# Value products of two attention steps run in one visit for every two steps, in a fused four-layer kernel on one core

## The chip, the core and the metric

The kernel runs on 1 core of one Trainium2 chip. The time is the device time of one execution in microseconds (us). Before the change three runs gave 1140.97, 1133.32 and 1127.84 us, median 1133.32. All arithmetic is float32 (some matmul operands are float32r, a few masks bf16).

## The reference, cut to what matters

The input has 2 batches of 1024 rows of 512 numbers. Four layers follow each other, each with a layer norm and a residual: a sigmoid attention with 4 heads, a routed feed-forward, a softmax attention with 32 heads that share one key and one value head of width 16, and the feed-forward again. The change touches the softmax attention only:

```python
scores = jnp.einsum('bqhd,bkd->bhqk', q, k) * scale          # 32 query heads, one key head
scores = jnp.where(causal, scores + alibi, NEG_INF)
probs = jax.nn.softmax(scores, axis=-1)
attn = jnp.einsum('bhqk,bkd->bqhd', probs, v).reshape(B, S, H)
return attn @ Wo
```

## The kernel before, in words

One function, `plan()`, writes the order of the whole kernel as a list of events. Each engine's program then walks the same list and emits its own part of every event, so the list is the order of each engine's queue. There is no planner with costs; the order is written by hand and by `softmax_events()`.

Most events are **units**. A unit is one piece of TensorE work that fills one of three PSUM pairs (`pair`, 128 x 1024 words each) and that ScalarE or VectorE then takes out. Unit number k uses pair k mod 3, and `room(u)` makes TensorE wait until unit k-3 has been taken:

```python
if u["k"] >= NPAIR:
    eng.wait_ge(*took_at(units[u["k"] - NPAIR]))
```

The softmax attention of a batch is made of 72 **steps**, numbered here 0 to 71: for each of 8 query tiles `qt` of 128 rows, for each of 2 halves of the heads, one step for each key tile `kt` up to `qt`. A step has

- two `exp` units (line 960, on the diagonal also 965 and 969): scores of 8 heads each, transposed; ScalarE takes them with an exponential of 128 x 1024 into one of 6 buffers `pb` (line 793);
- up to three `max` units (line 938, on the diagonal also 942 and 944): scores of a later query tile, of which VectorE takes the row maximum (line 1184). They have 128, 256, 384 or 512 key columns for each of two heads. After the 16 or 32 `max` units of a tile comes an `mt` unit (line 952), whose result goes by DMA into the query stack `qs`;
- the **value product** `pv` of an earlier step (line 838): it is no unit, uses the `pb` buffers of its two `exp` units, and sums into one of two PSUM banks `aux`. It waits for the first exponential of its step ahead of its first half and for the second ahead of its second half.

Within a step the order is `GROUP_ORDER`: exp, max, pv, exp, max, and then what is left of the step's `max` units. `pv` is that of the step two earlier (`LAG` = 2). Below, E1 and E2 are a step's exp units, Ma, Mb and Mc its max units. Steps 53 to 71 have no max unit, nor have 27 and 39 to 41.

When a half is complete (kt = qt), ScalarE copies its `aux` bank out (line 723, waiting for the product), and `put_off()` places what follows by counting products: `ot` (transpose, line 976, taken by VectorE at 1202 and 1207) after the next product, and for the second half `tt` (line 981) after the second and `wo` (line 986, eight matmuls) after the third.

`plan()` also hangs a list `tail` on the products: from the 53rd product of a batch on, each product is followed by the next entry: the norm of the next layer's first half, its `turn` (transposes, line 874), `logits` (line 890), the routing, `rT`, two `ins` (line 902) and four `outs` (lines 907 and 910), and in the first batch the next batch's first norm and `turn`, whose input is loaded by the SyncE queue after a store of the same rows of `x`.

Of the kernel before, what the change touches and what calls it, by code (L numbers as in the profile page):

```python
# [51 lines left out]
LAG = 2  # L52

def plan():
# [64 lines left out]
    for b in range(B):  # L120
# [41 lines left out]
        unit("act", "v", b, 0)  # L162

        first, rest = softmax_events()

        def softmax(e):
# [57 lines left out]
def softmax_events():  # L224

    groups = [(qt, half, kt) for qt in range(NT) for half in range(2) for kt in range(qt + 1)]  # L230
    extra = [[] for _ in groups]
    at, room_left = len(groups), 0
    first = []
    for qt in reversed(range(NT)):
        start = qt * (qt + 1) - LEAD
        if at > start:
            at, room_left = start, MAX_RATE
        us = [("mt", qt)] + [("max", qt, c, g) for c in reversed(range(qt // TPC + 1)) for g in reversed(range(G))]
        for u in us:
            if room_left == 0:  # L240
                at, room_left = at - 1, MAX_RATE
            (extra[at] if at >= 0 else first).insert(0, ("unit",) + u)
            if u[0] == "max":
                room_left -= 1
    ev = []
    waiting = []
    for n, (qt, half, kt) in enumerate(groups):
        ahead = extra[n]
        waiting.append((qt, half, kt))
        exps = [("unit", "exp", qt, half, kt, gp) for gp in range(2)]  # L250
        for what in GROUP_ORDER:
            if what == "exp":
                ev.append(exps.pop(0))
            elif what == "max" and ahead:
                ev.append(ahead.pop(0))
            elif what == "pv" and len(waiting) > LAG:
                q2, h2, k2 = waiting.pop(0)
                ev.append(("pv", q2, h2, k2))
                ev += after(q2, h2, k2)
        ev += ahead  # L260
    for q2, h2, k2 in waiting:
        ev.append(("pv", q2, h2, k2))
        ev += after(q2, h2, k2)

    return first, put_off(ev)

def after(qt, half, kt):
    if kt < qt:
        return []  # L270
    return [("late", 1, ("unit", "ot", qt, half))] + ([("late", 2, ("unit", "tt", qt)), ("late", 3, ("unit", "wo", qt))] if half == 1 else [])

def put_off(ev):

    out, late = [], []
    for e in ev:
        if e[0] == "late":
            late.append([e[1], e[2]])
            continue  # L280
        out.append(e)
        if e[0] == "pv":
            for x in late:
                x[0] -= 1
            out += [x[1] for x in late if x[0] <= 0]
            late = [x for x in late if x[0] > 0]
    return out + [x[1] for x in late]
# [971 lines left out]
```

## Time and profile before

| | |
|---|---|
| runs | 1140.97, 1133.32, 1127.84 us |
| profiled execution | 1135.01 us, span 1133.3 us |
| granted TensorE clock, mean | 0.900 of full |
| busy: TensorE, VectorE, ScalarE, GpSimd | 965.4, 632.0, 454.8, 122.2 us |
| chain that ended last | TensorE 61%, VectorE 12%, ScalarE 11%, issue 11% |

Busy time is an average over stages with different limits, and an engine's busy share does not say that the engine is the limit. The chain of waits names, going back from the end, what each piece of work was released by. A timeline lists the instructions of one engine in order of time: start, duration, engine, line, operation, tiles, count merged, and in brackets the idle time before and what ended it. TensorE's matmuls overlap, so the time from one start to the next is what a piece costs there, not its duration.

### The profile page before, as it was taken

To read this page: it belongs to the slowest core of one execution; us is meant where nothing else is said; L and a number is where in the kernel's file an instruction comes from. 1 tells how busy PE (TensorE), PEld (TensorE's weight loads), DVE (VectorE), ACT (ScalarE), POOL (GpSimd) and SP (SyncE) were. 2 spreads that over 40 slices of the span, in tenths; PEclk is the share of its full clock that TensorE was granted. 3 is DMA by queue.
4 is the path that set the end of the run, shared out by engine and by line. 5 is a ranking of instruction groups with operands and counts; after the bars stand their busy time and mean duration, and the time that the engine had idled before them with its cause. 6 is when DMAs were issued, how large, how long until landed. Compare 5 with 4: busy or idle time off the path is not lost.

```text
span 1133.3 us, 15789 instructions
## 1 busy us (share of the span) xinstructions
PE 965.4 (85%) x5951; PEld 521.5 (46%) x5951; DVE 632.0 (56%) x965; ACT 454.8 (40%) x548; POOL 122.2 (11%) x165
## 2 busy tenths in 40 slices
PE   3799988898888889897868998889888888989965
PEld 2666744643433333433546674555333333334443
DVE  5534534897485858633344254458775685782223
ACT  2234122034555565565423422211455564556611
POOL 4431201100000000200505011110000000010020
PEclk9899879679999989998988998885999999998976
DMA  7000016140040000002020000633101200000101
GB/s 230 1 1 1 1 17 106 29 77 2 1 70 8 1 2 1 3 1 74 1 75 1 1 1 1 93 59 59 20 1 30 48 2 2 1 3 1 38 0 38
DMA packets 36737, 31.13 MB, mean 27 GB/s; under 512 B 9765, under 2 KB 31281, under 8 KB 36602
## 3 DMA queue, kind: packets, MB, share of 16 engines
q1 hardware_dynamic: 30464, 25.71, 11.8%
q10 hardware_dynamic: 6202, 4.42, 1.5%
q8 instruction: 52, 0.85, 0.3%
q14 instruction: 19, 0.16, 0.0%
HBM read 8.61 MB, written 4.19 MB: 11 GB/s over the span
## 4 chain that ended last, share of the span: by engine, by line
PE 61%; DVE 12%; issue 11%; ACT 11%; POOL 2%; DMA 1%; ACTq 1%; DVEq 0%; POOLq 0%
PE aux L838 12%; PE pair L960 9%; ACT pb L793 8%; PE pair L938 6%; PE pair L986 5%; PE pair L882 5%; PE pair L910 5%; PE aux L824 4%; PE pair L917 3%; DVE xn L1064 2%; PE pair L890 2%; DVE nmx L1184 2%; DVE st L1095 2%; PE pair L874 2%; PE pair L976 1%
## 5 line engine op out<-in xcount | busy, mean ns | idle before, releaser
L793 ACT ACTIVATE pb<-pair 128x1024 f32<-128x1024 f32 x288 | 288.7, 1025 | 281.9 <-PE pair L960 161.0
L1184 DVE TENSOR_REDUCE mx<-pair 128x2 f32<-128x1024 f32 (+3 forms) x256 | 249.5, 1020 | 63.9 <-PE pair L944 36.4
L938 PE MATMUL pair<-kst_all,qs 64*128 64x512 f32 (+3 forms) x768 | 179.3, 472 | 12.1 <-DVE nmx L1184 4.0
L960 PE MATMUL pair<-qs,kst_all 64*128 64x512 f32 x576 | 142.6, 510 | 33.9 <-ACT pb L793 32.0
L838 PE MATMUL aux<-pb,vb 128*32 128x512 f32 x1152 | 161.5, 633 | 0.0
L960 PEld LDWEIGHTS pair<-qs,kst_all 64*128 64x128 f32 x576 | 55.1, 196 | 139.8 <-ACT pb L793 67.4
L938 PEld LDWEIGHTS pair<-kst_all,qs 64*128 64x128 f32 x768 | 83.9, 214 | 55.0 <-DVE mx L1184 19.7
L632 POOL TENSOR_TENSOR rstd<-ve,neghalf 128x4 f32<-128x4 f32 x16 | 16.2, 1015 | 796.6 <-DVE ve L1057 796.6
L1184 DVE TENSOR_REDUCE nmx<-pair 128x2 f32<-128x256 f32 (+3 forms) x128 | 97.6, 818 | 8.0 <-PE pair L944 7.0
L874 PE MATMUL pair<-ident,xn 128*128 128x128 f32 x256 | 43.1, 326 | 38.4 <-DVE xn L1064 38.4
L882 PE MATMUL pair<-work,xnT 128*128 128x512 f32 (+1 forms) x192 | 72.5, 521 | 3.9 <-DVE work L1103 3.6
L824 PE MATMUL aux<-work 128*128 128x128 f32 x576 | 69.1, 281 | 6.4 <-issue 6.4
L910 PE MATMUL pair<-wT,h_split 128*128 128x512 f32 x256 | 72.4, 428 | 0.0
L917 PE MATMUL pair<-xnT,wqkv 128*128 128x512 f32 x128 | 68.1, 693 | 4.9 <-ACT xnT L734 4.9
L824 PEld LDWEIGHTS aux<-work 128*128 128x128 f32 x576 | 67.7, 197 | 7.9 <-issue 7.6
L942 PE MATMUL pair<-after_q,place 64*128 64x128 bf16 x512 | 68.0, 262 | 0.0
L986 PE MATMUL pair<-wo,xnT 128*128 128x512 f32 x128 | 62.6, 634 | 1.8 <-ACT xnT L781 1.8
L1064 DVE TENSOR_SCALAR xn<-x,mv,rstd 128x512 f32<-128x512 f32 x64 | 51.7, 870 | 18.7 <-POOL rstd L632 18.7
L734 ACT ACTIVATE xnT<-pair 128x1024 f32<-128x1024 f32 x28 | 28.3, 1024 | 81.8 <-PE pair L874 81.8
L874 PEld LDWEIGHTS pair<-ident,xn 128*128 128x128 f32 x256 | 35.6, 169 | 48.0 <-issue 32.3
L910 PEld LDWEIGHTS pair<-wT,h_split 128*128 128x128 f32 x256 | 48.7, 200 | 17.3 <-issue 8.1
L944 PE MATMUL pair<-after_q,place 64*128 64x64 bf16 x512 | 55.4, 213 | 0.0
(142 smaller groups left out, 943.8 us busy)
## 6 DMA issues: line engine op xcount, KB each, us to landing
qs<-qT_hi SPq DMA_DIRECT2D x128, 64.0 KB, 2.4
x<-in_L_attn_a_x_dram SPq DMA_DIRECT2D x8, 512.0 KB, 4.3
qs<-narrow SPq DMA_DIRECT2D x32, 128.0 KB, 4.2
out_dram<-x SPq DMA_DIRECT2D x8, 512.0 KB, 2.8
qs<-q_early SPq DMA_DIRECT2D x32, 64.0 KB, 2.4
qs<-h_split SPq DMA_DIRECT2D x32, 64.0 KB, 2.4
signs<-in_L_ffn_weight_dram ACTq DMA_DIRECT2D x1, 1024.0 KB, 7.2
wqkv<-in_L_attn_b_Wqkv_dram ACTq DMA_DIRECT2D x8, 128.0 KB, 5.3
```

The source lines that it names most:

```text
L793: eng.activation(pb[:, n % NPB, :, :], bank[:, :, :], ACT.Exp).then_inc(act_took, 1)
L824: mm = eng.matmul(aux[n % 2][:, lo:lo + P], aw[m % 2][:, i, lo:lo + P], va[:, i, h * P:(h + 1) * P], start=(i == 0), stop=(i == t))
L838: mm = eng.matmul(aux[half][j * QR:(j + 1) * QR, :], vb[:, kt, :], pb[:, exp_index[u["k"]] % NPB, i, :], start=(kt == 0), stop=(kt == qt), ...
L874: mm = eng.transpose(bank[:, kt // 2, at:at + P], xn[:, t, kt * P:(kt + 1) * P], ident[:, :])
L882: mm = eng.matmul(bank[:, i - i0, w:CH], xnT[:, h, i * P:(i + 1) * P], qT[:, h, c * CH + w:(c + 1) * CH], start=True, stop=True)
L910: mm = eng.matmul(bank[:, 0, :], h[:, kt, t % TPC * P:(t % TPC + 1) * P], wT[:, kt, :], start=(m == 0), stop=(m == len(parts) - 1))
L917: mm = eng.matmul(bank[:, 0, :], wqkv[:, kt, k * P:(k + 1) * P], xnT[:, kt, c * CH:(c + 1) * CH], start=(kt == 0), stop=(kt == KT - 1))
L938: mm = eng.matmul(bank[:, i, 0:w], qs[mine, qt // 2 % NQS, g, qt % 2 * P:(qt % 2 + 1) * P], kst[qt // 2][mine, c * CH:c * CH + w], start=T ...
L960: mm = eng.matmul(bank[:, i, :], kst[qt // 2][mine, kt * P:(kt + 1) * P], qs[mine, qt // 2 % NQS, g:g + GQ, qt % 2 * P:(qt % 2 + 1) * P], ...
L986: mm = eng.matmul(bank[:, 0, :], attT[:, kt * P:(kt + 1) * P], wo[:, kt, :], start=(kt == 0), stop=(kt == KT - 1))
L1064: eng.tensor_scalar(xn[:, t, :], x[:, t, :], mv[:, t, 0:1], rstd[:, t:t + 1], ALU.subtract, ALU.mult).then_inc(xn_ready, 1)
L1184: eng.tensor_reduce(o, bank[:, :, 0:w], AX.X, ALU.max, negate=True).then_inc(dve_took, 1)
```

## The change

In the loop over the steps, the place `pv` of `GROUP_ORDER` now takes `LAG` = 2 entries from the waiting list at once when it holds more than 2, and no entry otherwise:

```diff
             elif what == "pv" and len(waiting) > LAG:
-                q2, h2, k2 = waiting.pop(0)
-                ev.append(("pv", q2, h2, k2))
-                ev += after(q2, h2, k2)
+                for q2, h2, k2 in waiting[:LAG]:
+                    ev.append(("pv", q2, h2, k2))
+                    ev += after(q2, h2, k2)
+                waiting = waiting[LAG:]
```

The list reaches 3 entries at step 2, falls to 1, and is 3 again at step 4. So every even step n from 2 to 70 holds the products of steps n-2 and n-1, and the odd steps hold none; the last two products stand at the end as before. `after()` and `put_off()` are unchanged and still count products, and so does `tail`: what they place after a product stands after it, also between the two products of a visit.

## Rows read from the trace of the kernel before

**Rows 1.** Page, section 1: busy us, share of the span, instructions
```profile
PE 965.4 (85%) x5951; PEld 521.5 (46%) x5951; DVE 632.0 (56%) x965; ACT 454.8 (40%) x548; POOL 122.2 (11%) x165
```
**Rows 2.** Windows: length, busy of PE, PEld, DVE, ACT, POOL, clock, DMA share, GB/s
```profile
360.00:407.00 47.00, 41.43 (x313) 17.13 (x312) 36.10 (x41) 25.83 (x27) 0.00 (x0) 1.00 0.01 2
407.00:414.50 7.50, 6.83 (x29) 1.90 (x31) 1.05 (x4) 3.10 (x4) 0.00 (x0) 0.54 0.02 4
440.00:462.00 22.00, 18.99 (x172) 8.01 (x172) 20.65 (x20) 11.76 (x12) 0.00 (x0) 1.00 0.01 2
```
**Rows 3.** Chain of waits in order of time, 446 to 450 us: start, us, what
```profile
446.68 0.99 PE aux L838 x8
447.68 0.45 PE pair L960 x2
448.14 1.03 ACT pb L793
449.22 0.50 PE pair L960 x2
```
**Rows 4.** Timeline, TensorE, two steps with unmasked max units of 512 columns
```profile
373.71 1.06 PE L838 MATMUL aux<-pb,vb 128*32 128x512 f32 x8
374.70 0.50 PE L960 MATMUL pair<-qs,kst_all 64*128 64x512 f32 x2
375.04 1.00 PE L938 MATMUL pair<-kst_all,qs 64*128 64x512 f32 x4
...
376.76 0.50 PE L938 MATMUL pair<-kst_all,qs 64*128 64x512 f32 x2
377.19 1.06 PE L838 MATMUL aux<-pb,vb 128*32 128x512 f32 x8
```
**Rows 5.** Timeline, TensorE and VectorE: a max unit and its taking; three masked ones
```profile
416.72 0.40 PE L938 MATMUL pair<-kst_all,qs 64*128 64x512 f32 x2
...
417.16 1.23 DVE L1184 TENSOR_REDUCE mx<-pair 128x2 f32<-128x1024 f32 x1 [8.48 <-PE pair L938]
...
452.16 3.49 DVE L1184 TENSOR_REDUCE mx<-pair 128x2 f32<-128x1024 f32 x3 [0.19 <-PE pair L944]
```
**Rows 6.** Timeline, TensorE, a step with masked max units of 512 columns
```profile
449.76 0.50 PE L938 MATMUL pair<-kst_all,qs 64*128 64x512 f32 x2
...
450.29 1.07 PE L838 MATMUL aux<-pb,vb 128*32 128x512 f32 x8
...
451.62 0.40 PE L938 MATMUL pair<-kst_all,qs 64*128 64x512 f32 x2
...
452.02 0.50 PE L938 MATMUL pair<-kst_all,qs 64*128 64x512 f32 x2
...
453.97 1.06 PE L838 MATMUL aux<-pb,vb 128*32 128x512 f32 x8
```
**Rows 7.** Timeline, TensorE, a step with masked max units of 128 columns
```profile
297.89 0.50 PE L960 MATMUL pair<-qs,kst_all 64*128 64x512 f32 x2
...
299.51 0.50 PE L960 MATMUL pair<-qs,kst_all 64*128 64x512 f32 x2 [0.72 <-ACT pb L793]
...
300.10 1.06 PE L838 MATMUL aux<-pb,vb 128*32 128x512 f32 x8
```
**Rows 8.** Timeline, TensorE, one value product's first four matmuls, where the window cuts it
```profile
399.68 0.64 PE L838 MATMUL aux<-pb,vb 128*32 128x512 f32 x4
```
**Rows 9.** Timeline, TensorE and ScalarE, two products in one visit, and the exponentials
```profile
1077.06 2.24 PE L838 MATMUL aux<-pb,vb 128*32 128x512 f32 x16
...
1071.62 6.58 ACT L793 ACTIVATE pb<-pair 128x1024 f32<-128x1024 f32 x7
```
**Rows 10.** Timeline, TensorE, two waits in the tail
```profile
498.38 0.47 PE L907 MATMUL pair<-narrow 64*128 64x512 f32 x1 [2.11 <-DVE h_split L1148]
...
531.13 3.65 PE L874 MATMUL pair<-ident,xn 128*128 128x128 f32 x16 [6.08 <-DVE xn L1064]
```

## The prediction

> **What bounds the kernel now.** I read the busy times first. TensorE is busy for 85% of the span, VectorE for 56%, ScalarE for 40% [rows 1]. That invites the reading that TensorE is the limit, and that a cheaper visit to the value products is a gain. The windows of the softmax stage say otherwise: at full clock TensorE is busy 41.43 of 47 us, VectorE 36.10, and near the end of the max units VectorE has 20.65 of 22 us, more than TensorE's 18.99 [rows 2]. So I went to the chain of waits. Through the steps it is one loop: value product, E2, ScalarE's exponential, E1 of the next step [rows 3], and by Ma to the next product. It closes because three PSUM pairs serve all units: with five units in a step, E1 may start only when the E2 ahead of it has been taken.
>
> The timelines give the pieces. Start to start on TensorE: an exp unit 0.33 us (374.70 to 375.04), a max unit ahead of a product 0.43 (376.76 to 377.19), a product 0.99 (373.71 to 374.70) [rows 4]. A step with unmasked max units of 512 columns takes 3.48 us (373.71 to 377.19) [rows 4], and three of VectorE's reductions take 3.49 [rows 5]: such steps are VectorE's. With masked ones a step takes 3.68 (450.29 to 453.97) [rows 6], and with 128 columns 3.20: 1.62 for the round from E2 through ScalarE to the next E1 (297.89 to 299.51), 0.59 for that E1 and Ma (to 300.10) [rows 7], and 0.99 for the product.
>
> **The change part by part.** No instruction is added or removed: it moves 35 of the 72 products of each batch, those of odd steps, to just behind their neighbour, one step earlier. I cost a pair of steps, an even one with two products and an odd one with none.
>
> *The double product itself.* The first four of a product's eight matmuls span 0.64 us [rows 8], all eight 1.06 [rows 4]: the second four come 0.42 later, so eight more cost 2 x 0.43 = 0.86 behind a product, and two take 0.99 + 0.86 = 1.85 us instead of 1.98. The bounds are 1.85 and 1.98; I take 1.86, as nothing in these rows stops the stream. It applies to 16 of the 35 visits; in the others an ot, wo or tail unit stands between the two.
>
> *Heavy pairs, unmasked, 512 columns.* From the start of Ma (even step) to that of Mb now lie a max unit 0.43, two products 1.86 and E2 0.33; a max unit reaches VectorE 0.44 later (416.72 to 417.16) [rows 5]. Four reductions of 1.16 (3.49 / 3) follow without a break: Mb, Mc, and Ma, Mb of the odd step; then the next Ma may start, as its pair was that Mb's, some 0.06 later (between ScalarE's end at 448.14 + 1.03 and 449.22 lie 0.05 [rows 3]). Sum 0.43 + 1.86 + 0.33 + 0.44 + 4.64 + 0.06 = 7.76 us, against 2 x 3.49 = 6.98. The same loop before is 0.43 + 0.99 + 0.33 + 0.44 + 1.16 + 0.06 = 3.41 for a step, under VectorE's 3.49: the single product was just covered by the work queued at VectorE, the double one is not, and VectorE stands idle for some 0.8 us per pair. Where another unit parts the products it is 0.9. I take 0.85 for 12 pairs of a batch: 10.2 us.
>
> *Heavy pairs, masked.* The max unit costs 0.53 ahead of the product (449.76 to 450.29) and reaches VectorE after 0.54 (451.62 to 452.16) [rows 5, 6]. Before: 0.53 + 0.99 + 0.33 + 0.54 + 1.16 + 0.06 = 3.61, measured 3.68, so the loop is the right one. After: 0.53 + 1.86 + 0.33 + 0.54 + 4.64 + 0.06 = 7.96 against 7.36, 0.6 x 4 pairs = 2.4 us.
>
> *Light pairs, 128 to 384 columns.* E2 of the even step to the next E1: 1.62, as before. The odd step then has no product, but ScalarE has two exponentials: 0.53 until the first starts (1.62 less its 1.03 and 0.06), 0.92 for the first ((6.58 - 1.02) / 6 [rows 9]), 1.02, 0.06: 2.53. Then E1, Ma and two products: 0.59 + 1.86 [rows 7]. Sum 6.60 against 6.40, 0.2; broken visits add 0.12. I take 0.25 x 6 = 1.5 us.
>
> These 22 pairs sum to 14.1 us a batch, 28 for both. Of this I take 25, as the first pair of each class starts without a queue at VectorE.
>
> *Pairs without max units.* A step is 2 x 0.33 + 0.99 = 1.65 us on TensorE and 2 x 0.92 = 1.84 on ScalarE, so ScalarE is full: 3.68 for a pair [rows 9]. After the change the second product needs E2 of the step just ahead, whose exponential has only then begun. The end of the old kernel has this very case: two products in one visit take 2.24 us instead of 1.85, and end at 1079.30, 1.10 after the last exponential (1071.62 + 6.58) [rows 9]. E2 behind it feeds ScalarE after 0.53 more: a loop of 1.10 - 0.07 + 0.53 + 1.02 + 2 x 0.92 = 4.42, 0.74 more than before. Ten pairs of a batch are of this kind: at most 7.4 us, and at least 0, since in the tail long pieces (logits, wo, outs) stand between the products. They cover the wait of the second product, but ScalarE then idles through them and has four exponentials to do at once, with E1 of the next even step waiting in the ring. The two ins fall into one visit, with ScalarE's and VectorE's rounds behind them; outs waits 2.11 us for that now [rows 10], and the turn stands right behind the second product while its norm is still running. I take 5 us for the first batch, whose end is hidden: the next turn already waits 6.08 us for loads [rows 10], though these start only after the outs, which are late. For the second I take 7. Together 12.
>
> **Sum:** 25 + 12 = 37 us on the profiled execution's 1135.0, which is 1172; it stands 1.7 over the median, so the median after is 1170 us. GpSimd's and SyncE's orders don't change against the units; their moves (max rows, stacks, stores) come as late as the units ahead of them. The exponentials never wait for a `pb` buffer: the product that frees one is now in the same place or one step earlier.
>
> **The rivals.**
> 1. *Fewer drains.* A product costs 0.99, of which its stream is 0.86; a max unit ahead of it costs 0.53 (449.76 to 450.29) where one ahead of another max unit costs 0.40 (451.62 to 452.02) [rows 6]. So a visit costs up to 0.26 beyond its stream. The page TensorEngine Tiling (Array Packing) of the Trainium skill, section Key Properties, says that changing the tiling mode drains TensorE; the price of 0.26 agrees with that. If TensorE were the limit, 31 unbroken visits saved would give 31 x 0.26 = 8 us: 1125, within 1%. Against it: the loop of rows 3 and VectorE's 20.65 of 22 us. Chance 0.07.
> 2. *Slack absorbs the second product.* If the queue at VectorE were longer than I think, heavy pairs would stay near 6.98 and 7.36, the products without max units would be covered by the tail, and only some 5 us of the 37 would be left: 1138. For it: TensorE's pieces overlap. Against it: the ring holds three units, so no more than two reductions (2.3 us) can be queued while 1.86 + 0.33 + 0.44 pass. Chance 0.05.
> 3. *Odd steps run free.* If odd steps shrank to their own work while even ones stayed as they are, masked pairs would fall to 6.98 and light ones by 0.5, with the 8 us of rival 1: 2 x (4 x 0.4 + 6 x 0.5) + 8 = 17, so 1116. It decides if the odd step's reductions start before its even step's end; the ring speaks against it. Chance 0.04.
> 4. *The clock falls too.* After a pause of TensorE, 7.5 us were granted 0.54 of full clock, nearly the lower level of 1.2 GHz [rows 2]; TensorE's work then takes twice as long, some 4 us more for a fall. TensorE's busy share in heavy pairs goes from 0.88 to 0.79. Six more falls add 24: 1194. Chance 0.09.
>
> **How the numbers follow.** My forecast has 0.75. Its own range comes from the terms: the heavy and light ones between 15 and 32, the rest between 2 and 22, so 1152 to 1189 from 1135.0, or 1150 to 1187 from the median. I go to 1148 for the scatter of a median and to 1190 for part of rival 4; about 2 in 10 stay outside. A measurement of this kernel can't tell less than about 1% (11 us) from no change. Faster by over 1%: rival 3, 0.04. Within 1%: rivals 1 and 2, 0.12. Slower: the forecast and rival 4, 0.84.
>
> **What would show it.** In the profile after, heavy pairs should repeat every 7.8 us (unmasked) and 8.0 (masked) with VectorE idle once a pair for 0.8 us, waiting for lines 938 or 944; light pairs every 6.6; in steps without max units TensorE's double product should take about 2.2 us or more, with ScalarE idle behind it. Busy times should stay as they are. The prediction is wrong if VectorE's reductions run on unbroken through a double product, or if the clock's mean moves by more than 0.02.

## The result

The changed kernel takes 1207.61 us (1205.68 to 1210.38, 4 runs) against 1134.1 us (1127.84 to 1140.97, 4 runs). The ratio is 1.0641, 95% interval 1.0611 to 1.067: 6.4% slower. I had forecast slower, 1170 us, with 1148 to 1190 as range. The direction was right and the size was half of what came: 73 us instead of 36.

The profiled execution has a span of 1203.9 us, 70.6 more than before. Its page, with the line that answers to [rows 1], then VectorE's reductions (line, engine, operation, tiles, count | busy us, mean ns | idle before and its main releaser):

```profile
PE 1005.3 (84%) x5951; PEld 539.0 (45%) x5951; DVE 632.1 (53%) x965; ACT 452.6 (38%) x548; POOL 122.0 (10%) x165
...
L1185 DVE TENSOR_REDUCE mx<-pair 128x2 f32<-128x1024 f32 (+3 forms) x256 | 248.3, 1019 | 90.8 <-PE pair L945 46.7
```

VectorE and ScalarE do the work of before (632.0 and 454.8 us then). TensorE, with the same 5951 matmuls, is busy 39.9 us longer: 1005.3 against 965.4. That is the surprise of the page, as no matmul was added, and I had written that busy times should stay. The other 30.7 us of the longer span are time in which TensorE stands. The mean granted clock went from 0.900 to 0.866, so the same matmuls ran more of the time at the lower level, 1.2 GHz. That is a move of 0.034, beyond the 0.02 that I had named as a sign of being wrong.

The chain of waits over a heavy pair shows the loop, start, us, what:

```profile
382.33 1.85 PE aux L839 x16
384.18 0.43 PE pair L961 x2
384.61 0.25 PE pair L939 x2
...
384.89 4.63 DVE mx L1185 x4
...
389.56 0.58 PE pair L939 x2
390.13 1.87 PE aux L839 x8
```

One visit of two products in 1.85 us, E2, Mb, then four reductions without a break for 4.63, then Ma and the next visit: 7.80 us, and the next visit costs more at once, because its first product alone takes 1.87. Where the chain before ran through ScalarE's exponential [rows 3], it now runs through VectorE's four reductions. VectorE's own timeline shows the gap that comes with it:

```profile
384.89 6.88 DVE L1185 TENSOR_REDUCE mx<-pair 128x2 f32<-128x1024 f32 x6 [0.85 <-PE pair L939]
...
395.45 6.55 DVE L1185 TENSOR_REDUCE mx<-pair 128x2 f32<-128x1024 f32 x6 [1.64 <-PE pair L939]
```

Two windows (columns as in [rows 2]), one in the odd step and one in the visit behind it, show what I had not priced:

```profile
385.40:389.00 3.60, 2.16 (x12) 1.04 (x12) 3.60 (x4) 2.41 (x3) 0.00 (x0) 1.00 0.02 5
389.50:393.00 3.50, 3.44 (x18) 1.13 (x18) 2.27 (x3) 0.99 (x1) 0.00 (x0) 0.55 0.00 0
```

In the odd step, which has no product, TensorE is busy for 2.16 of 3.6 us while VectorE is full. Then the clock falls, and the double visit that VectorE and ScalarE wait for runs at about half of it.

**Stage by stage.** I cut the softmax attention at the mt units of query tiles 3 to 7 (line 952 before, 953 after), which stand in the same place of the order in both. Before, first batch, and after, first batch:

```profile
262.70:316.70 54.00, 48.38 (x333) 21.18 (x333) 29.86 (x46) 24.17 (x26) 0.00 (x0) 0.97 0.01 2
316.70:359.80 43.10, 36.56 (x287) 15.73 (x285) 32.16 (x41) 23.46 (x25) 0.00 (x0) 1.00 0.33 51
359.80:407.70 47.90, 41.63 (x314) 17.29 (x314) 36.59 (x42) 25.83 (x27) 0.00 (x0) 1.00 0.01 2
407.70:462.90 55.20, 49.12 (x334) 18.38 (x334) 39.99 (x40) 29.67 (x31) 0.00 (x0) 0.94 0.01 2
```

```profile
263.20:321.80 58.60, 50.52 (x342) 21.79 (x342) 30.13 (x46) 24.24 (x27) 0.00 (x0) 0.94 0.01 2
321.80:373.20 51.40, 42.91 (x292) 18.30 (x290) 32.45 (x42) 23.04 (x25) 0.00 (x0) 0.87 0.27 43
373.20:426.20 53.00, 44.73 (x309) 17.85 (x309) 35.86 (x40) 25.68 (x27) 0.00 (x0) 0.94 0.01 2
426.20:488.40 62.20, 52.55 (x333) 20.73 (x334) 39.89 (x40) 29.59 (x31) 0.00 (x0) 0.86 0.01 2
```

| us, first / second batch | mt 3 to 4 | 4 to 5 | 5 to 6 | 6 to 7 | tail |
|---|---|---|---|---|---|
| before | 54.0 / 54.1 | 43.1 / 43.1 | 47.8 / 47.8 | 55.2 / 53.8 | 82.9 / 72.4 |
| after | 58.6 / 58.2 | 51.4 / 51.7 | 53.1 / 53.1 | 62.2 / 62.2 | 89.6 / 79.7 |
| lower clock, before | 3.2 / 3.2 | 0 / 0 | 0 / 0 | 6.6 / 3.2 | 13.3 / 13.0 |
| lower clock, after | 7.0 / 7.0 | 13.4 / 13.4 | 6.4 / 6.4 | 17.4 / 17.4 | 23.3 / 17.5 |

The ten stretches together are 65.6 us longer, with 87 us more at the lower clock. Their lengths repeat between the batches within 0.4 us in the first four columns where the clock does, which makes them a finer measure than whole runs.

### The profile page after: what moved, and what is told of

Read it like the earlier page. It is cut to its first block, busy times and chain, and to the rows that moved or that the text cites. A ratio compares the mean times of both kernels' runs of the same rounds, so it can differ in the third digit from the quotient of the medians.

```text
span 1203.9 us, 15789 instructions
## 1 busy us (share of the span) xinstructions
PE 1005.3 (84%) x5951; PEld 539.0 (45%) x5951; DVE 632.1 (53%) x965; ACT 452.6 (38%) x548; POOL 122.0 (10%) x165
## 3 DMA queue, kind: packets, MB, share of 16 engines
q10 hardware_dynamic: 6202, 4.42, 1.4%
## 4 chain that ended last, share of the span: by engine, by line
PE 58%; DVE 20%; issue 11%; ACT 7%; POOL 2%; DMA 1%; ACTq 1%; DVEq 0%; POOLq 0%
PE aux L839 13%; DVE mx L1185 9%; PE pair L939 6%; PE pair L987 5%; PE pair L961 5%; PE pair L883 5%; PE pair L911 5%; ACT pb L794 4%; PE aux L825 4%; DVE nmx L1185 3%; PE pair L918 2%; PE pair L891 2%; DVE xn L1065 2%; PE pair L977 2%; DVE st L1096 2%
## 5 line engine op out<-in xcount | busy, mean ns | idle before, releaser
L794 ACT ACTIVATE pb<-pair 128x1024 f32<-128x1024 f32 x288 | 285.7, 1025 | 263.8 <-PE pair L961 148.1
L1185 DVE TENSOR_REDUCE mx<-pair 128x2 f32<-128x1024 f32 (+3 forms) x256 | 248.3, 1019 | 90.8 <-PE pair L945 46.7
L939 PE MATMUL pair<-kst_all,qs 64*128 64x512 f32 (+3 forms) x768 | 185.7, 491 | 25.1 <-ACT pb L794 9.0
L839 PE MATMUL aux<-pb,vb 128*32 128x512 f32 x1152 | 176.8, 699 | 0.0
L939 PEld LDWEIGHTS pair<-kst_all,qs 64*128 64x128 f32 x768 | 87.5, 221 | 71.9 <-DVE mx L1185 33.0
L987 PE MATMUL pair<-wo,xnT 128*128 128x512 f32 x128 | 66.5, 666 | 1.8 <-ACT xnT L782 1.8
L1065 DVE TENSOR_SCALAR xn<-x,mv,rstd 128x512 f32<-128x512 f32 x64 | 51.7, 870 | 19.8 <-POOL rstd L633 19.8
```

Of the source, the lines that this page charges most:

```text
L794: eng.activation(pb[:, n % NPB, :, :], bank[:, :, :], ACT.Exp).then_inc(act_took, 1)
L839: mm = eng.matmul(aux[half][j * QR:(j + 1) * QR, :], vb[:, kt, :], pb[:, exp_index[u["k"]] % NPB, i, :], start=(kt == 0), stop=(kt == qt), ...
L939: mm = eng.matmul(bank[:, i, 0:w], qs[mine, qt // 2 % NQS, g, qt % 2 * P:(qt % 2 + 1) * P], kst[qt // 2][mine, c * CH:c * CH + w], start=T ...
L987: mm = eng.matmul(bank[:, 0, :], attT[:, kt * P:(kt + 1) * P], wo[:, kt, :], start=(kt == 0), stop=(kt == KT - 1))
L1065: eng.tensor_scalar(xn[:, t, :], x[:, t, :], mv[:, t, 0:1], rstd[:, t:t + 1], ALU.subtract, ALU.mult).then_inc(xn_ready, 1)
L1185: eng.tensor_reduce(o, bank[:, :, 0:w], AX.X, ALU.max, negate=True).then_inc(dve_took, 1)
```

## The experiments

At this point there were two accounts. **Theory A:** the loops are about as I priced them (37 us), and falls of TensorE's clock, which I had only as a rival, came on top. **Its rivals:** the tail units were bunched (B); the clock's falls cost nothing as they lie beside VectorE's work, and the loops are twice as large (C); what costs is pairing itself, by empty odd steps, wherever the two products stand (D).

**Where in a batch?** Pairs only up to step 53, and pairs only from step 54 on:

```diff
+                many = LAG if n < 54 else 1        # the other kernel: n >= 54
-                for q2, h2, k2 in waiting[:LAG]:
+                for q2, h2, k2 in waiting[:many]:
...
-                waiting = waiting[LAG:]
+                waiting = waiting[many:]
```

> Two products in one visit only up to step 53 of each batch, single ones from step 54 on. Theory A (the loops I priced, plus falls of TensorE's clock that I had left out): the max region lost about 26 us a batch between the result rows of the mt units, so 1134 + 52, about 1186 us, with a mean clock near 0.875. My own terms without the clock would give 1134 + 26 = 1160. Theory B (the loss comes from the tail units being bunched) would leave this kernel near 1145.

> The other half: single products up to step 53, two in a visit from step 54 on. Theory A: 7 us a batch, about 1148 us, near my 12 us for these steps. Theory B (bunched tail units): 1185 or more. The two halves should add up to the whole loss of 73 us if they are independent.

Measured: 1190.54 us (ratio 1.0518, 1.0489 to 1.0547) and 1150.81 us (1.0133, 1.0062 to 1.0205), with 1131.83 before beside them. So 58.7 and 19.0 us, which add up to 77.7, near the whole 73. The second is the less certain, with runs from 1137.97 to 1153.39; both medians are near what theory A gave. B falls: three quarters of the loss lie in the steps up to 53, where the max units are. The kernel with late pairs also gives the step order of before between mt 6 and 7 without a fall of the clock:

```profile
408.10:460.50 52.40, 46.27 (x334) 17.81 (x334) 40.01 (x40) 29.54 (x31) 0.00 (x0) 1.00 0.01 2
```

Beside it stand 55.2 and 53.8 us for the same order in the two batches of the kernel before, with 6.6 and 3.2 us at the lower clock. That is 2.8 / 6.6 = 0.42 and 1.4 / 3.2 = 0.44 us for each us at the lower clock. I call this the **price** of the lower clock.

**Two products in the even step, but not in one visit:**

```diff
-GROUP_ORDER = ("exp", "max", "pv", "exp", "max")
+GROUP_ORDER = ("exp", "max", "pv", "exp", "max", "pv2")
...
-            elif what == "pv" and len(waiting) > LAG:
-                for q2, h2, k2 in waiting[:LAG]:
+            elif (what == "pv" and len(waiting) > LAG) or (what == "pv2" and n >= LAG and n % 2 == 0):
+                q2, h2, k2 = waiting.pop(0)
```

> Even steps still hold two products and odd ones none, but not in one visit: the first in its old place behind Ma, the second behind Mb (order E1, Ma, product, E2, Mb, product, Mc). Theory A: between Ma and Mb lies one product again, so VectorE's queue covers it, and the second lies beside ScalarE's round: heavy pairs go back to about 7.1 us, 1140 to 1160 us. Theory D (what costs is that odd steps are empty of products, wherever in the even step the two stand): 1195 to 1210.

Measured: 1156.97 us (ratio 1.022, 1.0191 to 1.0248), clock 0.887. Two thirds of the loss are gone though odd steps are as empty of products as in the change. D falls, and the place of the second product decides: behind Mb, VectorE has work. 25 us are left. Falls of the clock are a part of them: the stretches mt 4 to 5 and 6 to 7 are 48.0 and 57.6 us with 6.7 and 10.4 us at the lower clock, while 3 to 4, with 3.2 as before, takes 53.0 and is 1 us shorter than before. But the whole execution has only some 34 us more at the lower clock than the kernel before, which at the price found below is 12 us. What the other half consists of was not traced.

**The visit as a whole behind Mb, and the single product behind E2:**

```diff
-GROUP_ORDER = ("exp", "max", "pv", "exp", "max")
+GROUP_ORDER = ("exp", "max", "exp", "max", "pv")      # changed kernel, two in a visit
+GROUP_ORDER = ("exp", "max", "exp", "pv", "max")      # kernel before, one in a visit
```

> Both products in one visit, as in the change, but behind Mb instead of behind Ma (order E1, Ma, E2, Mb, product, product, Mc). Theory A: the visit lies beside ScalarE's round from E2 and VectorE has Ma and Mb queued (2.3 us) while 1.86 us pass, so most of the loss goes: 1140 to 1165 us. Theory D (pairing itself costs, by empty odd steps and the clock): near 1200.

> The kernel before with its single product behind E2 instead of ahead of it (order E1, Ma, E2, product, Mb, Mc). The round E2, ScalarE, E1, Ma, E2 then holds no product: light steps fall from 3.2 towards 2.7 us, masked heavy ones from 3.68 to 3.5, unmasked ones stay at VectorE's 3.49. Theory A: 12 light steps x 0.5 + 8 masked x 0.2, twice: 15 us less, about 1118. If it is TensorE's work that limits: no change, 1134.

Measured: 1202.08 us (1.0612, 1.0552 to 1.0673) and 1202.65 us (1.0608, 1.0547 to 1.067). Both expectations missed, and the second by 85 us; the first kernel even came out where theory D had put it. The timeline of the kernel with one product behind E2 says why (TensorE, then VectorE):

```profile
396.70 0.50 PE L938 MATMUL pair<-kst_all,qs 64*128 64x512 f32 x2 [0.85 <-DVE mx L1184]
397.83 0.50 PE L960 MATMUL pair<-qs,kst_all 64*128 64x512 f32 x2 [0.63 <-DVE mx L1184]
398.26 1.94 PE L838 MATMUL aux<-pb,vb 128*32 128x512 f32 x8
...
391.03 3.49 DVE L1184 TENSOR_REDUCE mx<-pair 128x2 f32<-128x1024 f32 x3 [0.89 <-PE pair L938]
395.42 3.49 DVE L1184 TENSOR_REDUCE mx<-pair 128x2 f32<-128x1024 f32 x3 [0.90 <-PE pair L938]
```

With nothing between Ma and E2, TensorE stands 0.63 us for E2's PSUM pair, which VectorE still reads. Over the whole kernel lines 960 and 938 wait for VectorE's reductions 34.0 and 33.5 us, where they waited 0 and 0.7 before. Only then comes the product, and it delays Mb. At full clock VectorE idles 0.9 us in every step, and a step takes 4.39 us (391.03 to 395.42) instead of 3.49: over 24 unmasked steps in each of 2 batches that is an estimated 43 us of the 71. The clock falls besides (0.882 in the mean, 57 us more at the lower level than before, 19 us at the price below). In the old place the single product fills just this wait. I had taken the loop through ScalarE, where the product looked like pure cost, and not looked at what E2 would wait for once the product no longer stood ahead of it. The same wait, E2 for VectorE, is 14.8 us (26 times) in the changed kernel, in its odd steps. In the kernel with the visit behind Mb, E2 has the same wait in the even steps too (line 961 waits for VectorE 57 times, 32.5 us). A heavy pair of it at full clock:

```profile
389.28 0.50 PE L961 MATMUL pair<-qs,kst_all 64*128 64x512 f32 x2 [0.64 <-DVE mx L1185]
...
391.80 0.50 PE L939 MATMUL pair<-kst_all,qs 64*128 64x512 f32 x2
...
392.34 4.62 DVE L1185 TENSOR_REDUCE mx<-pair 128x2 f32<-128x1024 f32 x4 [0.85 <-PE pair L939]
```

E2 starts when the Mc of the step before has been taken. From there E2, Mb and the visit take 2.52 us to the start of Mc, and Mc reaches VectorE 0.54 later: 3.06 us, for which the reductions of Ma and Mb queued at VectorE (2.3 us) don't suffice. I had compared the 2.3 with the visit's 1.86 alone. From visit to visit it takes 7.74 us, as in the change itself.

**VectorE's loop taken away.** VectorE reduces only 128 of the 512 columns of max units wholly below the diagonal, in the kernel before and in the changed one:

```diff
-                    eng.tensor_reduce(o, bank[:, :, 0:w], AX.X, ALU.max, negate=True).then_inc(dve_took, 1)
+                    wr = P if c < qt // TPC else w
+                    eng.tensor_reduce(o, bank[:, :, 0:wr], AX.X, ALU.max, negate=True).then_inc(dve_took, 1)
```

> The kernel before, but VectorE reduces only 128 of the 512 columns of the max units that lie wholly below the diagonal (64 units of a batch; this part of the maximum is left out). It makes the heavy unmasked pairs light. Their steps then run at the round through ScalarE, about 3.35 us instead of 3.49: 12 x 2 x 0.14 x 2 batches = 7 us less, about 1127 us.

> The same with two products in a visit. Theory A: with short reductions VectorE's loop (7.76 us a pair) is gone, and the pair falls to the round through ScalarE, some 6.9 us at full clock: 24 x 0.8 = 19 us less than the changed kernel, about 1188, or less where the clock falls less. The difference to the cheap kernel before should be about 73 - 15 = 58 us. Theory C (VectorE's loop is all of the loss): the difference falls to 25 us or less.

Measured: 1120.75 us (0.9885, 0.983 to 0.9939) and 1156.63 us (1.0203, 1.0137 to 1.0269). With short reductions the change costs 35.9 us instead of 73. That is between the 58 of theory A and the 25 of C, and fits neither. Against the changed kernel they save 51 us, more than the 19 I gave the loop: the mean clock is 0.895 and the stretches mt 4 to 5 and 6 to 7 of the first batch have 3.6 and 0 us at the lower clock instead of 13.4 and 17.4. So the two causes are not independent. As I read it, VectorE's four reductions stretch the odd step, TensorE stands in it, the clock falls, and the next visit is longer, which stretches VectorE's gap. Of the 35.9 us, 27 us more at the lower clock are 9 at the price below; the 27 left are near the 26 that my terms give when each of the 12 unmasked heavy pairs costs 0.25 us, as light ones do: 2 x (3 + 2.4 + 1.5) + 12. In the last of these stretches, with no fall in either kernel, the difference is 54.0 to 51.6 us: 2.4 us for pairs that are light, masked or without max units, where my terms give some 3.

**The clock by itself.** Filler in the odd steps: bf16 matmuls with zero weights added into the open product bank, which change no value and add no wait.

```diff
+                    for _ in range(times):                       # 2, ahead of E2 and again behind it
+                        eng.matmul(aux[half][:, :], zeros[:, :], place[:, 0:P].unsqueeze(1).to_broadcast([P, GQ, P]),
+                                   start=False, stop=False)
```

> The changed kernel with filler in the odd steps, which hold no product: two bf16 matmuls of 512 columns with zero weights, added into the open product bank, ahead of E2 and two more behind E2, where TensorE waits for VectorE or ScalarE. They change no result and no wait; about 0.43 us each place. Theory A: the falls of the clock in these steps disappear in part (mean clock of the span from 0.866 towards 0.89) and the time falls from 1207 to about 1175 to 1190, although there is more work. Theory C (the clock's falls cost nothing, because they lie where VectorE or ScalarE is the limit): the time stays at 1207 or rises to 1215.

> The changed kernel with filler (two bf16 matmuls with zero weights) only ahead of E2 of the odd steps, where TensorE waits 0.63 us for VectorE in heavy pairs, and none behind E2, where it delays Mb. It asks what a us at the lower clock costs, with less work of its own than the first filler. The segments between mt units that repeat in one order give 0.3 to 0.45 us per us at the lower clock. Theory A (that price, and cheap filler here): 1185 to 1198 us, less than the first filler's 1202.6. Theory C (the clock's falls cost nothing): no less than 1207.

> The first filler kernel with half the filler: one matmul in each of the two places. If the filler's own work hid the gain from the clock, half of it gives 1190 to 1200 us as long as the clock stays near 0.90. If the clock falls back to 0.87, about 1207.

> Control: the kernel before with the first filler in the same places of its odd steps (behind the product, ahead of E2, and behind E2). Its clock hardly falls in these steps, so this is the price of the filler's work where it lies on the loop: some 56 places of 2 x 0.2 us a batch, at most 45 us in all; I expect 1150 to 1165 us. If the filler were free the time would stay at 1132.

| kernel | us, median | ratio, interval | clock of the profiled execution |
|---|---|---|---|
| changed | 1207.61 | 1.0641, 1.0611 to 1.067 | 0.866 |
| filler of 2, both places | 1202.55 | 1.0616, 1.0578 to 1.0654 | 0.902 |
| filler of 1, both places | 1194.65 | 1.0536, 1.0495 to 1.0576 | 0.881 (at 1202.09 us; the other four 0.890 to 0.892) |
| filler of 2, ahead of E2 alone | 1190.52 | 1.0494, 1.0454 to 1.0534 | 0.887 |
| before, filler of 2, both places | 1174.31 | 1.0351, 1.0308 to 1.0393 | 0.907 |

The first filler alone looked like C: the clock came back (0.902 in the profiled execution, 0.896 and 0.897 in the others) and only 5 us with it, outside what theory A had given. The control decides how to read that. In the kernel before, whose clock hardly falls in these steps, the same filler costs 42 us, more than I expected, as it lies on the loop. Placed where TensorE waits anyway, ahead of E2 alone, it makes the changed kernel 17 us faster though it adds work: C falls. That it helps by the clock and not otherwise is seen where the clock fell as much as without it: from mt 5 to 6, with 6.4 us at the lower clock in either kernel, the stretch takes 53.4 and 53.3 us against 53.1, so there the filler costs 0.2 or 0.3 us and gains nothing. The price of the lower clock is best read from stretches that repeat. In the kernel with filler ahead of E2, the two batches differ between mt 3 and 4 by their clock alone:

```profile
265.60:324.40 58.80, 51.70 (x348) 22.23 (x348) 30.23 (x46) 24.41 (x27) 0.00 (x0) 0.94 0.01 2
845.90:902.10 56.20, 49.03 (x348) 21.41 (x348) 30.05 (x46) 24.37 (x27) 0.00 (x0) 1.00 0.01 2
```

That is 2.6 us for 7.1 at the lower clock, 0.37. All kernels here together give fourteen such comparisons, of a stretch between the same mt units in the same order with a different time at the lower clock. They scatter from 0.06 (54.8 against 55.0 us with 6.6 and 9.9, the visit behind Mb) to 0.50 (54.3 against 56.1 with 6.5 and 10.1, filler of 1). Summed, they are 23.9 us for 71 at the lower clock, a price of 0.34. The changed kernel as a whole gives 0.25: with filler ahead of E2 the profiled execution is 13.4 us shorter with some 54 us less at the lower clock, and has the filler's own cost in it. The two of the kernel before give 0.43.

At 0.34 the 87 us more at the lower clock cost 30 of the 65.6 us, and 36 are left for the loops; between 0.25 and 0.43 it is 22 to 37 and 28 to 44. This division is an estimate.

## Why the prediction was right and wrong

**The double product** took what I said: 1.85 us in the chain, and 384.12 less 382.26 = 1.86 from start to start. No matmul waited between the two, and the 0.12 us saved per visit is real and of no use.

**Heavy pairs, unmasked:** 7.76 us forecast; 7.81 from visit to visit (382.26 to 390.07), with VectorE idle for 0.85, as forecast. Right, at full clock.

**Heavy pairs, masked:** 7.96 forecast. At full clock, in the kernel with filler ahead of E2, VectorE starts its six reductions every 8.28 us, with 1.40 idle between:

```profile
458.98 6.88 DVE L1194 TENSOR_REDUCE mx<-pair 128x2 f32<-128x1024 f32 x6 [0.97 <-PE pair L948]
467.26 6.88 DVE L1194 TENSOR_REDUCE mx<-pair 128x2 f32<-128x1024 f32 x6 [1.40 <-PE pair L954]
```

The term was 0.3 us a pair too small (the filler has a part in that that I can't separate). In the changed kernel itself these visits come 8.69 and 9.19 us apart, with the clock fallen in between.

**Light pairs:** 6.60 forecast, 6.68 measured (300.75 to 307.43, 128 columns) at full clock. Right.

**Pairs without max units:** the loop of 4.42 us is there as worked out. ScalarE's groups of four exponentials start 4.43 us apart, with 0.66 idle, and the visit takes 2.45 instead of 1.85:

```profile
553.05 2.45 PE L839 MATMUL aux<-pb,vb 128*32 128x512 f32 x16
...
551.54 3.77 ACT L794 ACTIVATE pb<-pair 128x1024 f32<-128x1024 f32 x4 [1.27 <-PE pair L961]
555.97 3.77 ACT L794 ACTIVATE pb<-pair 128x1024 f32<-128x1024 f32 x4 [0.66 <-PE pair L961]
```

From the last mt unit to the last `wo` the batches lost 6.7 and 7.3 us where I had 5 and 7, but 3 and 2 of it belong to the clock by the price above.

**The step that failed** is the sum, 25 + 12 = 37: it held no term for the clock, and so put TensorE's extra time at the lower clock at nothing. I had the falls of the clock only as rival 4, a separate outcome with a chance of 0.09, though my own figure for TensorE's share in a heavy pair (0.79 instead of 0.88) and the fall in [rows 2] pointed to them. More time at the lower clock came in every stretch between the mt units, in both batches alike: by the price above about 30 us, where 37 of 73 were missing. The loops themselves are 36 us by the same price (27 up to the last mt unit, 9 in the tails), near the 37 of the sum. The clock was not an alternative to the loops but came with them, so it belonged in the sum. Rival 4 had its size wrong as well, in both factors: six falls of 7.5 us are 45 us at the lower clock and the profiled execution has some 95 more, and a fall of 7.5 us costs about 2.5 us at the price of 0.34, not 4. The page TensorE: Matmul & The Clock Gate of the Trainium skill, section Part 1: The HAM clock gate, states that the throttled clock is the default and that activity releases it; the trace agrees, with a granted clock of 1.00 in the sparse odd step at 385.4 and of 0.55 in the stretch right behind it.

The place of the falls matters too. In the odd step VectorE is full, and a slower TensorE would delay little there; that is argued, not shown. But this fall comes behind it, when the two products stand in a row on the loop. Where OT and TT part them, the visit takes 4.60 us up to E2 (390.07 to 394.67). The same visit at full clock, in the kernel with the visit behind Mb, takes 3.16 (397.68 to 400.84).

**Rival 1**, fewer drains, fell: the visits are shorter and the kernel is not. **Rival 2**, slack at VectorE, fell: VectorE's idle time ahead of its reductions into `mx` went from 63.9 to 90.8 us. **Rival 3** fell: odd steps do shrink, to 2.5 us where VectorE is idle, but the even ones grow by more.

What stays open: how the 65.6 us divide between loops and clock, beyond the bounds given; the two causes feed each other, so that a division is only one way of counting. Open too is half of what the split order still costs. No version came out that beats the kernel before. The split order was 1 us shorter per batch between mt 3 and 4, less than a run can tell.

## What to carry to other kernels

When a ring of buffers couples three engines, price a move by the loop it lengthens on the fullest engine: from one unit that feeds it to the next one, minus what is queued there. Here one product (0.99 us) fitted under VectorE's queue and two (1.85 us) did not, although two in a row are cheaper than two apart. Ask also what wait a piece hides where it stands: the single product moved behind E2 looked like a gain and cost 71 us. And a change that makes TensorE's work uneven needs a term for the clock in the sum, not a rival beside it: read the granted clock of the stretch behind each pause, and compare stretches of the same order that differ in it.

## What was not expected of the hardware

The same stretch of the same order comes out equal within 0.4 us in two batches and several kernels as long as the granted clock agrees, and otherwise differs by 0.34 us for each us at the lower clock on average (0.06 to 0.50 in single comparisons). And work added to TensorE in its pauses made the kernel faster by 17 us (1207.61 to 1190.52), with the mean clock up from 0.866 to 0.887.
